# Two layers with attention and experts: norm roots on GpSimd, projections one chunk ahead, expert results numbered by partition

## The chip, the cores and the metric

One core of a Trainium2 chip. TensorE (PE) does matmuls, VectorE (DVE), ScalarE (ACT) and GpSimd (POOL) the elementwise work, SyncE (SP) issues most transfers. The metric is the time of one execution in microseconds (us), median of several runs.

## The reference

4096 tokens (16 sequences of 256), width 128. Layer 0: embedding with a convolution of three taps, a recurrent mixer, and a layer of experts (8 experts, 2 chosen per token, hidden 512). Layer 1, on which the change bears, is attention and experts:

```python
...
h = h + combine(expert_results, weights)       # end of layer 0
n = layernorm(h)                               # (x - mean) / sqrt(var + 1e-5)
q, k, v = n @ Wq + bq, n @ Wk + bk, n @ Wv + bv  # 8 heads of 16
o = softmax(q @ k.T / sqrt(16)) @ v            # within a sequence of 256
h = h + o @ Wo + bo
n = layernorm(h)                               # input of the router
h = h + experts(n)                             # 8 experts, 2 chosen, hidden 256
```

(This is a condensed form in words of code, not the source.)

## The kernel before

The residual h stays in SBUF, 32 tiles of 128 tokens. Work goes in 8 chunks of 4 tiles, that is 512 tokens or two sequences. Every engine has its own program, written out by hand in order; semaphores join them, and an instruction that waits holds all behind it on its engine. `after(engine, semaphore, n)` waits for n counts.

*Experts.* Routed rows are scattered to DRAM by GpSimd (`dispatch`, L584 to 602: per chunk four copies of token numbers, L593, and eight indirect DMAs, L595). SyncE loads them in slots (`ffn_sync`), TensorE computes, GpSimd scatters the results to `ybuf` by token number (L636). `collect` (L395) fetches `ybuf` back into `Y`, 512 bytes a token; `combine` (VectorE, L1218 to 1227) adds the two results, weighted, to h.

*Attention, chunk i.* The norm is made of `norm_stats` (VectorE, L990), `norm_root` (ScalarE square root, L696 to 699), `norm_finish` (VectorE reciprocal L1005, application L1009), `norm_pe` (TensorE transposes, L1424 to 1428, into bank 4) and `norm_evac` (ScalarE, L701 to 704). There are two of these a chunk: norm_F ahead of the projections and norm_R, of the finished chunk, ahead of the router. `project` (TensorE, L1654) makes queries and keys; `high` and `low` (ScalarE L839, VectorE L1277) write them as two fp16 parts to HL; `stack` on SyncE (L379 to 394) writes HL to DRAM and reads it back in twelve pieces (L391) into one of two buffers QK, when all scores of the chunk that last used it are done; L393 waits for that. `values` (TensorE, then VectorE L1284 with the bias) fills V32.

Per sequence n (two a chunk; b = 0 and 1, called first and second half) there are four passes p. In each TensorE makes `scores_k` of n, into banks 0 and 1, for ScalarE's `exponentials` (L850), and `scores_q` of sequence n + 1, into banks 2 and 3, for VectorE's `maxima` (L1292). Both pairs of banks are single: the next pass waits for the reader. After the passes come `weigh` (L1704), the transposed maxima (copied by ScalarE, L845), and, in the next half, `turn_sums`, `divide`, `turn_back`, `output` and `residual`.

What else stands in which pass of which half is written out in `chunk` of each engine (ScalarE L862, VectorE L1325, TensorE L1739): in chunk i, half 0, passes 0 and 1 project chunk i + 1, and its scores are first read in half 1, pass 0. Router, counts and `places` of chunk i - 1 close half 1 of chunk i, and GpSimd then dispatches it whole. Chunks 1 to 4 run in a loop of two chunks a turn, chunks 0, 5, 6 and 7 are written out.

## Time and profile before

| what | value |
|---|---|
| median of 3 runs | 1001.19 us (1001.06 to 1002.24) |
| the profiled execution, its own time | 997.39 us |
| its span | 995.6 us |
| mean granted TensorE clock | 0.826 |
| busy PE / DVE / ACT / POOL | 698.6 / 630.4 / 410.3 / 451.1 us |

The profiled execution is one run: every duration below is from it. Busy time of an engine is the union of its instructions. The granted clock is the share of full speed that TensorE was given: 1.0 is 2.4 GHz, 0.5 is 1.2 GHz. In a timeline row stand start, length, engine, line, operation, output<-input, count, and in brackets the idle time before it with what ended it. "PEld" is TensorE's weight load, "SPq" SyncE's queue.

### The profile page before, as it was taken

How to read it: one execution, taken by the hardware profiler on the slowest of the kernel's cores; microseconds unless marked ns; L12 is line 12 of the kernel's file. 1: busy time of each engine (PE TensorE's matmuls, PEld its weight loads, DVE VectorE, ACT ScalarE, POOL GpSimd, SP SyncE). 2: the span in 40 equal slices, each digit the busy share in tenths (PEclk: the TensorE clock that was granted, in tenths of full speed). 3: DMA queues.
4: the chain of work that ended last, by engine and by line, in shares of the span. 5: the costliest groups of instructions: out<-in, count | busy, mean ns of one | idle time of the engine just before them, and what ended most of it. 6: DMA issues, size and time to landing. Idle time of an engine off the chain costs nothing.

```text
span 995.6 us, 21127 instructions
## 1 busy us (share of the span) xinstructions
PE 698.6 (70%) x6030; PEld 522.0 (52%) x6031; DVE 630.4 (63%) x1718; ACT 410.3 (41%) x734; POOL 451.1 (45%) x629
## 2 busy tenths in 40 slices
PE   3999687768720599989972577888788851999800
PEld 2888455544410488878861244445454441888700
DVE  3457599737772377877654457677777643776616
ACT  1234433432240255555541246556665451555500
POOL 6783380005788177765550000321333244577740
PEclk9999999967855799999995567877787775999955
DMA  6599996041111423111105311211222001333236
GB/s 211 156 277 289 306 297 246 0 169 32 53 45 40 133 60 97 55 53 57 54 9 141 92 43 54 75 45 31 74 75 71 16 26 50 86 95 100 71 94 170
DMA packets 77618, 100.77 MB, mean 101 GB/s; under 512 B 10330, under 2 KB 62302, under 8 KB 76800
## 3 DMA queue, kind: packets, MB, share of 16 engines
q1 hardware_dynamic: 65872, 73.84, 25.2%
q0 software_dynamic: 11696, 26.32, 8.3%
q8 instruction: 25, 0.41, 0.2%
q14 instruction: 25, 0.20, 0.1%
HBM read 76.97 MB, written 59.05 MB: 137 GB/s over the span
## 4 chain that ended last, share of the span: by engine, by line
PE 51%; issue 12%; DVE 11%; POOL 10%; SPq 6%; DMA 5%; ACT 5%; DVEq 1%; POOLq 0%; ACTq 0%
PE PS L1395 39%; PE PS L1620 7%; POOL xbuf L595 7%; SPq L391 4%; DVE h L1224 3%; PE PS L1589 2%; POOL ybuf L636 2%; DVE early L1292 2%; DMA region<-stack_dram 2%; DVE xn L1009 1%; DMA ybuf<-work 1%; SPq L401 1%; PE PS L1428 1%; POOL xrow L593 1%; ACT work L850 1%
## 5 line engine op out<-in xcount | busy, mean ns | idle before, releaser
L636 POOL DMA_INDIRECT ybuf<-work x160 | 171.8, 1073 | 112.7 <-ACT work L817 67.9
L1395 PE MATMUL PS<-work,region 128*128 128x256 bf16 (+1 forms) x1472 | 164.2, 346 | 0.0
L595 POOL DMA_INDIRECT xbuf<-xrow,pos x128 | 128.4, 1003 | 40.9 <-POOL xrow L593 20.7
L804 ACT ACTIVATE work<-PS 128x512 f32<-128x512 f32 x120 | 71.6, 597 | 166.3 <-PE PS L1395 166.3
L1199 DVE TENSOR_TENSOR work<-work,PS 128x512 f32<-128x512 f32 x120 | 82.5, 688 | 64.5 <-PE PS L1395 54.3
L593 POOL COPY xrow<-cn 128x2 int32<-128x2 int32 x64 | 16.2, 253 | 231.8 <-DVE pos L1136 231.6
L1395 PEld LDWEIGHTS PS<-work,region 128*128 (+1 forms) x1472 | 108.0, 109 | 24.4 <-issue 10.0
L1395 PE MATMUL PS<-early 128*128 128x256 f32 x416 | 103.8, 393 | 11.2 <-ACT early L738 5.8
L1395 PE MATMUL PS<-region 48*128 48x256 f16 x512 | 70.8, 327 | 48.5 <-SPq L393 23.3
L1620 PE MATMUL PS<-region,work 128*128 x1440 | 101.4, 221 | 4.5 <-ACT work L817 3.6
L1292 DVE TENSOR_REDUCE early<-PS 128x4 f32<-128x1024 f32 x64 | 78.0, 1219 | 38.3 <-PE PS L1395 37.4
L1395 PEld LDWEIGHTS PS<-early 128*128 128x128 f32 x416 | 78.5, 195 | 32.3 <-ACT early L738 10.1
L1620 PEld LDWEIGHTS PS<-region,work 128*128 128x128 bf16 x1440 | 88.9, 98 | 11.5 <-issue 7.3
L1589 PE MATMUL PS<-idb,early 128*128 128x128 bf16 x320 | 31.9, 224 | 81.4 <-DMA early<-xbuf 46.9
L1204 DVE TENSOR_TENSOR work<-work 128x512 bf16<-128x512 f32 x120 | 87.3, 728 | 1.5 <-ACT work L808 1.4
L850 ACT ACTIVATE work<-PS 128x1024 f32<-128x1024 f32 x64 | 65.5, 1023 | 23.3 <-PE PS L1395 23.1
L808 ACT ACTIVATE work<-work 128x512 bf16<-128x512 f32 x120 | 74.7, 622 | 0.3 <-DVE work L1199 0.3
L1395 PEld LDWEIGHTS PS<-region 48*128 48x128 f16 x512 | 27.0, 107 | 84.6 <-DVE early L1292 27.6
L1185 DVE COPY work<-PS 128x512 bf16<-128x512 bf16 x80 | 33.6, 420 | 55.6 <-PE PS L1589 55.6
L1589 PEld LDWEIGHTS PS<-idb,early 128*128 128x128 bf16 x320 | 21.0, 99 | 85.1 <-issue 83.5
L1224 DVE SCALAR_TENSOR_TENSOR h<-region,wts,h (+1 forms) x128 | 37.3, 354 | 41.0 <-SPq L408 36.5
L1395 PE MATMUL PS<-work,xT 128*128 128x256 bf16 x480 | 60.4, 276 | 0.0
(300 smaller groups left out, 1221.8 us busy)
## 6 DMA issues: line engine op xcount, KB each, us to landing
xbuf<-blank SPq DMA_DIRECT2D x2, 16512.0 KB, 95.9
early<-xbuf SPq DMA_DIRECT2D x80, 129.0 KB
region<-ybuf SPq DMA_DIRECT2D x32, 256.0 KB, 4.7
region<-stack_dram SPq DMA_DIRECT2D x96, 64.0 KB
region<-w SPq DMA_DIRECT2D x2, 2048.0 KB, 44.7
stack_dram<-HL SPq DMA_DIRECT2D x16, 256.0 KB, 2.3
region<-w POOLq DMA_DIRECT2D x3, 1024.0 KB, 5.7
ybuf<-work POOLq DMA_INDIRECT x160
```

Source lines behind the costliest of these rows:

```text
L595: pool.indirect_dma_start(xbufs[layer], bass.IndirectOffsetOnAxis(ap=pos[:, t, k:k + 1], axis=0), xrb[:, t, :], None).then_inc(s_scat[2 if ...
L636: pool.indirect_dma_start(ybuf, bass.IndirectOffsetOnAxis(ap=dest[:, n, a:a + 1], axis=0), ysb[:, n % 4, a, :], None, bounds_check=2 * CAP ...
L804: act.activation(sg[:, j % 2, :], bank[2 * (j % 2)], ACT.Silu).then_inc(f_sg, 1)
L808: act.activation(hh[:, (j - 1) % 4, :, :].rearrange("p c n -> p (c n)"), h32[:, (j - 1) % 2, :], ACT.Copy).then_inc(f_hh, 1)
L850: act.activation(PT[:, p % 2, 4 * (p // 2):4 * (p // 2) + 4, :].rearrange("p s n -> p (s n)"), PS[:, 0:2, :].rearrange("p a n -> p (a n)") ...
L1199: dve.tensor_tensor(h32[:, j % 2, :], sg[:, j % 2, :], bank[2 * (j % 2) + 1], ALU.mult).then_inc(f_hm, 1)
L1204: dve.tensor_tensor(hl[:, (j - 1) % 4, :, :].rearrange("p c n -> p (c n)"), h32[:, (j - 1) % 2, :], hh[:, (j - 1) % 4, :, :].rearrange("p ...
L1224: last = dve.scalar_tensor_tensor(row, Y[:, ds(i * CH + j, 1), k, :].rearrange("p a f -> p (a f)"), wts[:, k, ds(i * CH + j, 1)], row, ALU ...
L1292: dve.tensor_reduce(nm[:, p // 2, 4 * (p % 2):4 * (p % 2) + 4], PS[:, 2:4, :].rearrange("p a (c n) -> p (a c) n", c=2), AX, ALU.max, negat ...
L1395: return pe.matmul(o, lhsT, rhs, start=first, stop=last)
L1589: last = pe.transpose(o[:, at:at + P], xs[:, j // per, t, a * P:(a + 1) * P], idb[:, :])
L1620: last = pe.matmul(bank[6 + m][:, tw], x[:, j % 4, c, tw], w, start=(q == c == t == 0 and w is w_hi and x is hh), stop=(q == per - 1 and c ...
```

## The change

Five things. (1) norm_root and norm_finish are replaced in the attention stage: GpSimd (`norm_scale`) adds epsilon, takes the power -0.5, refines it by one step, and forms the scale and the bias; ScalarE (`norm_apply`) applies them to h. The statistics stay on VectorE. (2) norm_F, projections and high and low parts run two chunks ahead of the exponentials instead of one, in half 0, passes 1 to 3, from a buffer of their own (xnF); `values` stays one chunk ahead, is copied by ScalarE, and its bias is multiplied by Wo once and added to the output's bias. (3) Count, `places` and the dispatch of a chunk come one chunk later, and the dispatch in two parts with a norm_scale between. (4) Loops of the stage are written out, and the maxima are written to both halves of their tile by one instruction, so the copy L1298 goes. (5) Token numbers in `ybuf` go by partition first (32 p + t instead of 128 t + p), so that a fetch of `collect` moves 2 KB in one piece for each partition.

```diff
@@ -394,11 +397,11 @@
 def collect(layer, store=False):
-    y = ybuf[0:2 * CAP].rearrange("(k t p) f -> k p t f", k=2, p=P)
+    y = ybuf[0:2 * CAP].rearrange("(k p t) f -> k p t f", k=2, p=P)
     def fetch(c):
         for k in range(2):
-            sp.dma_start(Y[:, c * CH:(c + 1) * CH, k, :], y[k, :, c * CH:(c + 1) * CH, :]
+            sp.dma_start(Y[:, k, c * CH:(c + 1) * CH, :], y[k, :, c * CH:(c + 1) * CH, :]
                          ).then_inc(s_res[c % 4], 16)
...
@@ -595,11 +598,11 @@
             pool.indirect_dma_start(xbufs[layer], bass.IndirectOffsetOnAxis(ap=pos[:, t, k:k + 1], axis=0),
                                     xrb[:, t, :], None).then_inc(s_scat[2 if k else (t - t0) // 2], 16)
-    rows(0, t0)
-    rows(0, t0 + 2)
-    for half in range(2):
-        pool.wait_ge(s_scat[half], 16 * 2 * (r + 1))
-        rows(1, t0 + 2 * half)
+    for k in choices:
+        for half in range(2):
+            if k:
+                pool.wait_ge(s_scat[half], 16 * 2 * (r + 1))
+            rows(k, t0 + 2 * half)
...
+def norm_scale(k, q):
+    after(pool, s_mv, k + 1)
+    v, y, t = rq[:, 0, :], rs[:, q, :], rq[:, 2, :]
+    link(pool.tensor_scalar(v, mv[:, q, :, 1], EPS, None, ALU.add))
+    link(pool.tensor_tensor(y, v, rq[:, 1, :], ALU.pow))
+    link(pool.tensor_tensor(t, y, y, ALU.mult))
+    link(pool.tensor_tensor(t, t, v, ALU.mult))
+    link(pool.tensor_scalar(t, t, -0.5, 1.5, ALU.mult, ALU.add))
+    link(pool.tensor_tensor(y, y, t, ALU.mult))
+    link(pool.tensor_tensor(t, mv[:, q, :, 0], y, ALU.mult))
+    pool.tensor_scalar(nb[:, q, :], t, -1.0, None, ALU.mult).then_inc(a_rs, 1)
+link(pool.memset(rq[:, 1, :], -0.5))
 for i in range(3):
+    norm_scale(norm_F(i), i % 2)
+for i in range(2):
     bias(i)
 for k in range(3):
     pool.wait_ge(s_scat[k], 8 * NT * (1 + k // 2))
 pool.wait_ge(s_zero[1], 16)
 for i in range(NC):
-    dispatch(1, i)
+    if i > 1:
+        dispatch(1, i - 2, (0,))
+    if i > 0:
+        norm_scale(norm_R(i - 1), 0)
+    if i > 1:
+        dispatch(1, i - 2, (1,))
+    if i + 2 < NC:
+        bias(i + 2)
     if i + 3 < NC:
-        bias(i + 3)
+        norm_scale(norm_F(i + 3), 1)
+dispatch(1, NC - 2, (0,))
+norm_scale(norm_R(NC - 1), 0)
+dispatch(1, NC - 2, (1,))
+dispatch(1, NC - 1)
 results(1)
...
+def values(i, buf):
+    after(act, a_v, i + 1)
+    after(act, a_pv, 4 * i - 4)
+    apart(act)
+    act.activation(V32[buf][:, :, :, 0:DH],
+                   bank[5][:, :].rearrange("p (t s e) -> p t s e", t=CH, s=H), ACT.Copy).then_inc(a_vs, 1)
...
+def norm_apply(k, i, q, lows):
+    after(act, a_rs, k - 2 * NC + 1)
+    after(act, s_xt, k)
+    after(act, s_lo, lows)
+    for j in range(CH):
+        row = h[:, ds(i * CH + j, 1), :].rearrange("p a f -> p (a f)")
+        last = act.activation(xn[:, j, :], row, ACT.Identity, bias=nb[:, q, j:j + 1],
+                              scale=rs[:, q, j:j + 1])
+    last.then_inc(s_xn, 1)
+def chunk(i, buf):
...
     more = not (isinstance(i, int) and i > NC - 3)
+    lows = NC if first else NC + i - 1
     for b in range(2):
         n = 2 * i + b
         if b or not first:
@@ -870,36 +920,37 @@
             exponentials(n, p)
             if p == 1 and (b or not first):
                 attended(n - 1)
-            if b == 0 and p < 2 and not last:
-                high(i + 1, p)
+            if b == 0 and p == 0 and not last:
+                values(i + 1, 1 - buf)
+            if b == 0 and p == 0 and more:
+                norm_apply(norm_F(i + 2), i + 2, 0 if first else 1, lows)
+            if b == 0 and p == 1 and more:
+                norm_evac(norm_F(i + 2), xnF[:, :], bank[4])
+            if b == 0 and p > 1 and more:
+                high(i + 2, p - 2)
+            if b == 1 and p == 0 and not first:
+                norm_apply(norm_R(i - 1), i - 1, 0, lows)
             if b == 1 and p == 1 and not first:
                 norm_evac(norm_R(i - 1), xnT[:, :], bank[4])
                 route_act(norm_R(i - 1), i - 1)
-            if b == 1 and p == 2 and more:
-                norm_root(norm_F(i + 2), 1)
         if not (b and last):
             maxima(n + 1)
-        if b == 0 and not first:
-            norm_root(norm_R(i - 1))
-        if b == 1 and more:
-            norm_evac(norm_F(i + 2), xnT[:, :], bank[4])
-norm_root(norm_F(0))
-norm_root(norm_F(1), 1)
-norm_evac(norm_F(0), xnT[:, :], bank[4])
+norm_apply(norm_F(0), 0, 0, NC)
+norm_evac(norm_F(0), xnF[:, :], bank[4])
 for w in range(2):
     high(0, w)
-norm_evac(norm_F(1), xnT[:, :], bank[4])
...
-    chunk(2 * b + 1)
-    chunk(2 * b + 2)
-for i in range(NC - 3, NC):
-    chunk(i)
+for i in range(NC):
+    chunk(i, i % 2)
 sums(2 * NC - 1)
 attended(2 * NC - 1)
-norm_root(norm_R(NC - 1))
...
@@ -1222,7 +1273,7 @@
         for j in range(CH):
             row = h[:, ds(i * CH + j, 1), :].rearrange("p a f -> p (a f)")
             last = dve.scalar_tensor_tensor(
-                row, Y[:, ds(i * CH + j, 1), k, :].rearrange("p a f -> p (a f)"),
+                row, Y[:, k, ds(i * CH + j, 1), :].rearrange("p a f -> p (a f)"),
                 wts[:, k, ds(i * CH + j, 1)], row, ALU.mult, ALU.add)
         last.then_inc(s_comb, 1)
...
-    apart(dve)
-    dve.tensor_tensor(V32[buf][:, :, :, 0:DH], bank[5][:, :].rearrange("p (t s e) -> p t s e", t=CH, s=H),
-                      rows_sb[:, 0, :].rearrange("p (s e) -> p s e", s=H).unsqueeze(1).to_broadcast(
-                          [P, CH, H, DH]), ALU.add).then_inc(a_vs, 1)
 def maxima(n, p):
     after(dve, a_sc, 4 * n + p + 1)
     after(dve, a_ntr, n)
-    dve.tensor_reduce(nm[:, p // 2, 4 * (p % 2):4 * (p % 2) + 4],
-                      PS[:, 2:4, :].rearrange("p a (c n) -> p (a c) n", c=2),
+    rows_ = nm[:, p // 2, :].rearrange("p (a h) -> p a h", a=2)[:, :, 2 * (p % 2):2 * (p % 2) + 2]
+    dve.tensor_reduce(rows_, PS[:, 2:4, :].rearrange("p a (c n) -> p a c n", c=2),
                       AX, ALU.max, negate=True).then_inc(a_mx, 1)
-def maxima_twice(n):
-    after(dve, a_mx, 5 * n + 4)
-    dve.tensor_copy(nm[:, :, QB:QB + H], nm[:, :, 0:H]).then_inc(a_mx, 1)
 def divide(n):
...
-def norm_attended(i, finish=True):
+def norm_attended(i):
     after(dve, s_h3, 2 * i + 2)
+    after(dve, s_xn, norm_R(i - 1) + 1 if i else norm_F(2) + 1)
     norm_stats(norm_R(i), rows(i))
-    if finish:
-        finish_attended(i)
-def finish_attended(i):
-    after(dve, s_lo, NC + i)
-    norm_finish(norm_R(i), rows(i))
+def routed_attended(i):
+    low_parts(i + NC, i)
+    route_dve(i + NC, i)
+    choices(i + NC)
 def chunk(i, buf):
-    first, last = isinstance(i, int) and i == 0, isinstance(i, int) and i == NC - 1
-    more = not (isinstance(i, int) and i > NC - 3)
+    first, last, more = i == 0, i == NC - 1, i < NC - 2
     for b in range(2):
         n = 2 * i + b
         for p in range(4):
             if not (b and last):
                 maxima(n + 1, p)
-            if p == 0 and b == 1 and not first:
-                finish_attended(i - 1)
             if p == 0 and (b or not first):
                 divide(n - 1)
-            if b == 0 and p < 2 and not last:
-                low(i + 1, p)
+            if b == 0 and p == 0 and i > 1:
+                places(i + NC - 2, i - 2)
             if p == 2 and (b or not first):
                 residual(n - 1, i + b - 1, 1 - b)
-            if p == 2 and b == 1 and not first:
-                low_parts(i + NC - 1, i - 1)
-            if p == 1 and b == 1 and more:
-                combine(i + 2, i + 2)
-                norm_stats(norm_F(i + 2), rows(i + 2), 1)
-            if p == 3 and b == 1 and more:
-                after(dve, s_lo, NC + i)
-                norm_finish(norm_F(i + 2), rows(i + 2), 1)
-        if not (b and last):
-            maxima_twice(n + 1)
-        if b == 0 and not last:
-            values(i + 1, 1 - buf)
-        if b == 0 and not first:
-            norm_attended(i - 1, False)
-        if b == 1 and not first:
-            route_dve(i + NC - 1, i - 1)
-            choices(i + NC - 1)
-            places(i + NC - 1, i - 1)
+            if b == 0 and p > 1 and more:
+                low(i + 2, p - 2)
+            if b == 0 and p == 3 and not first:
+                norm_attended(i - 1)
+            if b == 1 and p == 1 and i + 3 < NC:
+                combine(i + 3, i + 3)
+            if b == 1 and p == 2 and i + 3 < NC:
+                after(dve, s_xn, norm_F(i + 2) + 1)
+                norm_stats(norm_F(i + 3), rows(i + 3), 1)
+            if b == 1 and p == 3 and not first:
+                routed_attended(i - 1)
+    if last:
+        places(i + NC - 1, i - 1)
+after(dve, a_bv, 1)
+dve.tensor_tensor(rows_sb[:, 1, :], rows_sb[:, 1, :], bank[2][:, 0:P], ALU.add)
 combine(0, 0)
 norm_stats(norm_F(0), rows(0))
-after(dve, s_lo, NC)
-norm_finish(norm_F(0), rows(0))
 combine(1, 1)
 norm_stats(norm_F(1), rows(1), 1)
 for w in range(2):
     low(0, w)
-norm_finish(norm_F(1), rows(1), 1)
-values(0, 0)
 for p in range(4):
...
-chunk(0, 0)
-with dve.Fori(0, (NC - 4) // 2) as b:
-    chunk(2 * b + 1, 1)
-    chunk(2 * b + 2, 0)
-for i in range(NC - 3, NC):
+    if p < 2:
+        low(1, p)
+combine(2, 2)
+after(dve, s_xn, norm_F(0) + 1)
+norm_stats(norm_F(2), rows(2))
+for i in range(NC):
     chunk(i, i % 2)
...
-        after(pe, s_qp, NC if isinstance(i, int) and i == 0 else NC + i - 2)
         after(pe, a_vs, i)
-    mm(bank[4 + w][:, :], wqk_sb[:, w, :], xnT[:, :], True, True).then_inc(a_qk, 1)
+    mm(bank[4 + w][:, :], wqk_sb[:, w, :], xnF[:, :], True, True).then_inc(a_qk, 1)
 def values(i):
+    after(pe, s_xev, norm_F(i) + 1)
     after(pe, a_lo, 2 * i + 2)
+    after(pe, s_qp, NC if isinstance(i, int) and i < 2 else NC + i - 2)
     for j in range(CH):
-        last = mm(bank[5][:, j * P:(j + 1) * P], xnT[:, j * P:(j + 1) * P], wv_sb, True, True)
+        last = mm(bank[5][:, j * P:(j + 1) * P], xnF[:, j * P:(j + 1) * P], wv_sb, True, True)
     last.then_inc(a_v, 1)
+def norm_chunk(k, projected):
+    after(pe, a_lo, projected)
+    norm_pe(k, bank[4])
 def stack(buf, which, g, par, b, at, w):
     return QK[buf][QB * par:QB * par + 3 * DH, 4 * which + g, b * T + at:b * T + at + w]
 def scores_q(n, buf, b, p):
-    after(pe, a_mx, 5 * n + p)
+    after(pe, a_mx, 4 * n + p)
...
-                norm_pe(norm_R(i - 1), bank[4])
+            if b == 0 and p == 0 and i > 1:
+                count_pe(i + NC - 2)
+            if b == 0 and p == 0 and not end:
+                values(i + 1)
             if p == 1 and (b or not first):
                 turn_back(n - 1)
+            if b == 0 and p == 1 and more:
+                norm_chunk(norm_F(i + 2), 2 * i + 3)
             if p == 2 and (b or not first):
                 output(n - 1)
-            if b == 1 and p == 3 and not first:
+            if b == 0 and p > 1 and more:
+                project(i + 2, p - 2)
+            if b == 1 and p == 1 and not first:
+                norm_chunk(norm_R(i - 1), 2 * i + 5 if more else 2 * NC)
+            if b == 1 and p == 2 and not first:
+                after(pe, a_lo, 2 * i + 6 if more else 2 * NC)
                 route_pe(norm_R(i - 1), i + NC - 1, 1)
         weigh(n, i, buf, b, 0)
         if not (b and end):
             maxima(n + 1)
-        if b == 0 and not end:
-            values(i + 1)
-        if b == 1 and not (isinstance(i, int) and i > NC - 3):
-            norm_pe(norm_F(i + 2), bank[4])
         weigh(n, i, buf, b, 1)
-        if b == 1 and not first:
-            count_pe(i + NC - 1)
+    if end:
+        count_pe(i + NC - 1)
+mm(bank[2][:, 0:P], rows_sb[:, 0, :], wo_sb, True, True).then_inc(a_bv, 1)
...
@@ -1859,8 +1894,8 @@
 arrays["wqk"], arrays["bqk"] = wqk, bqk
 arrays["wvo"] = np.stack([a["L1_attn_Wv"][order].transpose(1, 0, 2).reshape(P, P),
                   a["L1_attn_Wo"].reshape(H, DH, P)[order].reshape(P, P)], 1)
-arrays["rows"] = np.ascontiguousarray(np.broadcast_to(
-np.stack([a["L1_attn_bv"][order].reshape(P), a["L1_attn_bo"]]), (P, 2, P)))
+arrays["rows"] = np.stack([np.broadcast_to(a["L1_attn_bv"][order].reshape(P, 1), (P, P)),
...
```

## Rows read from the trace of the kernel before

**Rows 1.** Windows by stage, the attention stage: us, busy of each engine, granted clock, DMA.
```profile
563.00:807.00 244.00, 196.32 (x1687) 114.63 (x1687) 166.23 (x497) 140.85 (x184) 58.71 (x78) 0.76 0.17 52
```

**Rows 2.** Timeline of ScalarE, 556 to 830 us: the copy of the transposed maxima.
```profile
562.96 0.38 ACT L845 ACTIVATE early<-PS 128x256 f16<-128x256 f32 x1 [6.32 <-PE PS L1687]
...
593.13 0.38 ACT L845 ACTIVATE early<-PS 128x256 f16<-128x256 f32 x1 [2.55 <-PE PS L1687]
...
691.56 0.38 ACT L845 ACTIVATE early<-PS 128x256 f16<-128x256 f32 x1 [3.46 <-PE PS L1687]
...
703.57 0.38 ACT L845 ACTIVATE early<-PS 128x256 f16<-128x256 f32 x1 [1.71 <-PE PS L1687]
...
722.89 0.38 ACT L845 ACTIVATE early<-PS 128x256 f16<-128x256 f32 x1 [3.46 <-PE PS L1687]
...
785.85 0.38 ACT L845 ACTIVATE early<-PS 128x256 f16<-128x256 f32 x1 [3.69 <-PE PS L1687]
...
796.40 0.39 ACT L845 ACTIVATE early<-PS 128x256 f16<-128x256 f32 x1 [1.33 <-PE PS L1687]
```

**Rows 3.** Waits of 563 to 807 us: us in total, times, longest.
```profile
PE PS L1395 <- SPq L393: 17.5, 7, 3.0
```

**Rows 4.** The chain of waits, 655 to 722 us: start, length, what.
```profile
669.50 0.45 SPq L391
...
674.29 2.26 DMA region<-stack_dram
```

**Rows 5.** Windows of chunk 3 and of an earlier stage: us, busy, granted clock, DMA.
```profile
662.00:674.00 12.00, 10.30 (x106) 5.77 (x104) 8.84 (x17) 7.44 (x10) 8.05 (x12) 1.00 0.41 123
674.00:679.00 5.00, 2.09 (x28) 1.25 (x26) 2.90 (x13) 3.09 (x4) 1.75 (x2) 0.99 0.24 74
679.00:692.00 13.00, 11.30 (x73) 7.34 (x68) 11.80 (x49) 7.60 (x10) 0.00 (x0) 0.50 0.00 0
...
175.00:200.00 25.00, 18.35 (x72) 12.54 (x70) 18.04 (x16) 11.32 (x29) 0.00 (x0) 1.00 0.00 0
```

**Rows 6.** Groups by form, 563 to 807 us: count, busy, mean ns, idle before.
```profile
L1292 DVE TENSOR_REDUCE early<-PS 128x4 f32<-128x1024 f32 x60 | 73.1, 1218 | 30.6 <-PE PS L1395 29.7 <-issue 0.7
...
L699 ACT ACT_TABLE_LOAD x13 | 16.7, 1283 | 0.2
...
L1428 PE MATMUL PS<-sh_sb,xn 128*128 128x128 f32 x52 | 14.0, 424 | 1.9 <-DVE xn L1009 1.9
...
L1009 DVE TENSOR_SCALAR xn<-h,mv,rs 128x128 f32 x32 | 8.9, 343 | 0.9
```

**Rows 7.** Groups by form, ScalarE, whole run.
```profile
L759 ACT ACTIVATE GH<-PS 128x128 f32<-128x128 f32 x1 | 0.3, 273 | 0.0
```

**Rows 8.** Timeline of GpSimd and VectorE, 46 to 52 and 110 to 134 us.
```profile
48.73 0.59 POOL L486 TENSOR_TENSOR s_<-s_ 128x1 f32<-128x1 f32 x1
...
49.39 0.19 POOL L487 TENSOR_TENSOR s_<-s_ 128x1 f32<-128x1 f32 x1
...
117.86 2.29 DVE L1072 TENSOR_TENSOR_SCAN work<-ttmp,work 128x1024 f32<-128x1024 f32 x1
117.95 2.18 POOL L540 TENSOR_TENSOR s_<-s_ 128x1 f32<-128x1 f32 x1
```

**Rows 9.** Timeline of GpSimd, 800 to 846 us: the last chunk's scatters.
```profile
826.49 0.19 POOL L593 COPY xrow<-cn 128x2 int32<-128x2 int32 x1 [2.73 <-DVE pos L1136]
...
836.98 0.96 POOL L595 DMA_INDIRECT xbuf<-xrow,pos  x1 [0.30 <-issue]
```

**Rows 10.** Timeline of VectorE and ScalarE, 524 to 565 us: start of the stage.
```profile
528.53 2.31 DVE L1224 SCALAR_TENSOR_TENSOR h<-region,wts,h 128x128 f32<-128x128 f32 x8 [11.66 <-SPq L408]
...
540.48 0.58 ACT L704 ACTIVATE xnT<-PS 128x512 f32<-128x512 f32 x1
```

**Rows 11.** DMA issues: KB each, median us to landing.
```profile
region<-ybuf SPq DMA_DIRECT2D x32, 256.0 KB, 4.7
...
out<-h SPq DMA_DIRECT2D x8, 256.0 KB, 2.3
```

54 lines of the change are left out of this document (25 added, 29 removed).

## The prediction

> **What bounds the kernel now.** I read the busy time by stage first. The reader is to see that the attention stage from its first exponentials lasts 244 us, that TensorE is busy for 196.3 of them, and that its granted clock there is only 0.76 of full speed [rows 1]. A busy TensorE at a low clock is not a full TensorE: the question is why the clock falls. Next I read when the transposed maxima of each sequence are copied (line 845, once a sequence, two sequences to a chunk), which gives the length of every chunk [rows 2]: chunk 0 takes 30.2 us, chunks 1 to 4 together 129.8 (32.4 each), chunks 5 and 6 together 63.0. Chunk 4 shows the shape of all: its first half takes 12.0 us (691.56 to 703.57), its second 19.3 (to 722.89).
>
> Then the waits: TensorE stood still seven times, 17.5 us in all and 3.0 at the longest, for the semaphore behind line 393, the stack of queries and keys [rows 3]. In the chain of waits this is the hand-over of each chunk: projection, high and low part, twelve issues of about 0.47 us on SyncE, and 2.26 us of landing, in the end awaited by the second half's scores [rows 4]. The windows of chunk 3 show what follows: TensorE at clock 1.00 with 10.3 of 12 us busy before the wait, 2.1 of 5 us busy in it, and then 13 us at clock 0.50, busy for 11.3 of them [rows 5]. So one late transfer (and, right behind it, the table change of ScalarE) costs its own 2 to 3 us and then halves the clock (2.4 to 1.2 GHz) for the rest of the chunk. This is what bounds the stage.
>
> **The change, part by part.** *Projections one chunk ahead.* The stack of chunk i+2 is written in chunk i. Its read-in waits until chunk i's scores are done, since it reuses their buffer. The twelve issues (5.7 us) and 2.3 us of landing [rows 4] then start about 3 us before chunk i+1 and end some 5 us into it; the scores that read it start about 13 us into it. The wait at line 393 goes, with about 8 us to spare; next late is the norm that I come to now.
>
> *Roots on GpSimd.* ScalarE loses 13 square roots with a table load of 1.283 us each, and the load back to the exponential behind them [rows 6], about 5 us a chunk, some of it on the path, since TensorE waits for the exponentials. VectorE loses two reciprocals, the two applications of the norm (eight instructions of 0.34 us that overlap, 1.1 us for four [rows 6]), the values (0.7 us) and the doubled maxima, about 3.7 us a chunk. GpSimd gains eight chained instructions for each norm. Seven are ordinary ones of 0.19 us, 0.28 with the semaphore between them (the row behind the power starts 0.66 us after it, its own 0.59 and 0.08 more); the power took 0.59 us on one element a partition [rows 8]. Here it has four: the lower bound is 0.6 us, the upper, if all its extra time is paid per element, 0.19 + 4 x 0.40 = 1.8. I take 1.2, the middle, since no row with four is there. One norm_scale is then 7 x 0.28 + 1.2 = 3.2 us, between 2.6 and 3.8. A GpSimd instruction beside VectorE's work can be far longer: one of 128x1 took 2.18 us beside a scan of 2.29 [rows 8]. In the attention most of VectorE's time is maxima, read from PSUM, so I add this only at the start of the stage.
>
> The Trainium skill ("GPSIMD Engine Reference", Specifications) says that GpSimd shares its SBUF interface with VectorE and contends with instructions of two SBUF inputs. The trace agrees, by the 2.18 us just named. By that rule alone the move to GpSimd is a risk; it is the last rival below.
>
> ScalarE gains the application: four instructions of 128x128 with a scale and a bias from memory. A plain 128x128 took 0.27 us [rows 7]; the pointers add a little each, so 0.36, and 1.1 to 1.4 us for four. It also gains the values, 0.6 us, and stays at about 17 us a chunk, far under its length. The Trainium skill ("ScalarE: Activation LUTs", What ACT_TABLE_LOAD costs) puts a switch at about 2.66 us with its drain. In this trace the exponential starts 1.29 us after its load does, so the sum goes by 1.28; by the page's figure the same removal would be worth up to twice as much of ScalarE's time.
>
> *The length of a chunk.* First half: 12.4 us as the mean of the looped first halves, nearly at full clock (12.0 in rows 2). Added are the transposes of the norm (four of 0.42, about 1.0 in a row) and the count, moved here from the second half: 13.8 us. Second half: VectorE was busy 2.9 + 11.8 us in 674 to 692 [rows 5]; its instructions there sum to about 16, as neighbours overlap. Less 4.0 that leave or move (statistics, two applications, two reciprocals, the copy) it has about 12.3 us, with four maxima of 1.22 [rows 6] among them. TensorE needs the 10.6 us of the last chunk's first half (785.85 to 796.40 in rows 2), less 1.0 for that half's start at low clock, 1.9 for transposes and routing, and about 1 us of waiting for the root: laid out by hand, statistics end at 14.0 us of the chunk, GpSimd is done at 17.2, ScalarE at 18.3, where TensorE would be ready at 17.4. That is 12.3 and 12.5 before any waiting of one for the other; I take 13.2. A steady chunk is then 27.0 us, if the clock holds.
>
> *The sum*, against the profiled execution of 997.4 us (span 995.6):
> Chunks 1 to 4: 129.8 - 108.0 = 21.8 less. Chunks 5 and 6: chunk 5 has no combine in its second half, 26.0; chunk 6 has no projection, 10.6 + 1.1 for the values + 12.1 = 23.8; 63.0 - 49.8 = 13.2 less. Chunk 0 starts at the low clock either way: 30.2 - 27.7 = 2.5 less. Last chunk: two table loads go, the wait for the root comes, 0.6 less.
> Start of the stage: before, the first copy of the transposes (540.48 in rows 10) stood behind the second square root on ScalarE, about 3.6 us late. After, it stands behind its own chunk alone, but with the root 3.2 us, stretched by the combine (2.31 us for eight, all inputs in SBUF [rows 10]) beside it: 2.0 less.
> Behind the stage: GpSimd runs in order. The last root now stands behind four scatters of chunk 6, and that chunk's other four ahead of chunk 7's eight, which take 11.5 us from 826.49 to 837.95 [rows 9]. It starts about 1.0 us late behind them, takes 3.2 us where the square root and the reciprocal, its table loaded ahead, took about 0.6, and is applied 0.2 us slower: 3.8 us. Chunk 6's own places come about 1.7 us earlier, as its routing moved up a pass: 2.1 more.
> Numbering by partition: fetches of the results go from pieces of 512 bytes to 2 KB. A fetch of 256 KB takes 4.7 us to land among others, a store of the same size 2.3 [rows 11]. Only the first fetch of each of the two collections is on a path; behind it VectorE sets the pace. The gain is between -1 (a worse order of addresses) and 2 x 2.0. The bytes are the same and the small pieces are landed in a steady stream, so I take the value near no change, 1.0 in all.
> The maxima copy, unrolled loops (VectorE's register steps of about 0.1 us ahead of each combine) are inside the chunks' numbers. The product for the bias, one matmul and one addition, is hidden by the first fetch (6 us); without that cover it would cost about 1.
> Sum: 21.8 + 13.2 + 2.5 + 0.6 + 2.0 - 2.1 + 1.0 = 39.0 us less: 958.4 for the profiled execution, and against the median of 1001.2, which lies 3.8 above it, 962.2 us.
>
> **The rivals.** *The clock falls all the same.* Between the second half's first and second pass TensorE now waits for the root through GpSimd and ScalarE. With a power of 1.8 us its idle time there is near 2 us, no less than the waits that took the clock down in rows 5. Against it: between 175 and 200 us TensorE was busy for 18.35 of 25 us in short gaps and kept 1.00 [rows 5]. If it falls in each chunk, the rest of the second half (5.5 us of matmuls at full speed) takes up to twice as long, less the waits that this fills: 2.5 us a chunk, over 6.5 chunks 16: 978.
>
> *The better end.* The power costs 0.6, a first half stays at 12.4, the fetches gain 4: 0.6 + 1.0 us a chunk and 3 more, 13 in all: 949.
>
> *The wait only moves.* If the chunk stays at 32 us because VectorE, then ScalarE in order behind the norm, take the stack's place, only the start and the loads at the end are won: 999 to 1001. VectorE's sum of about 24 us a chunk speaks against it.
>
> *Slower: GpSimd's root.* Its place is ScalarE's norm_apply in the second half, with the remaining exponentials, and so TensorE, queued behind. It decides from a norm_scale of 3.2 + 3.4 = 6.6 us on, if the clock falls too (39 - 16 = 23 us, over 6.5 chunks 3.4 to 3.5). If all eight steps lay beside a two-input VectorE instruction of 1.2 us, it would be 9.8 us: 6.6 a chunk, 43 in all: 962 + 43 + 16 = 1021. This is the Trainium skill's rule of the shared interface at its worst. Against it: what VectorE runs there is maxima and the division, both from PSUM.
>
> That the change doesn't do what it says I exclude but for the order: the stack's buffer is free in time only if SyncE isn't late.
>
> **How the numbers follow.** Forecast (clock holds) 0.54, its own range 954 to 971 (roots of 2.6 to 3.8 us, first half 13 to 14.5, fetches -1 to 4). Clock falls 0.27 (972 to 985). Better end 0.06. Only moves 0.04. Slower 0.09. What a measurement of this kernel can tell from no change is 0.2%, 2 us. The range 947 to 985 leaves out the last two and the ends. Faster 0.87, same 0.04, slower 0.09.
>
> **What would show it.** The wait behind line 393 gone from the list; no table load between exponentials; GpSimd's eight steps of the norm at 2.6 to 3.8 us; chunks of 27 us by the copy of the maxima; a granted clock above 0.95 in the stage. Wrong if the clock stays under 0.85 (then 978), if ScalarE waits over 3 us a chunk for GpSimd, or if the read-in of the stack is still awaited.

## The result, and the profile after

The changed kernel takes 984.37 us (979.35 to 987.43, four runs), the kernel before 1001.12 (1000.45 to 1002.24, four runs) beside it: a ratio of 0.9834, 95% interval 0.9806 to 0.9862. It is faster by 16.8 us. The prediction said 962.2 and 39 us less; the direction was right, but the gain is 16.8 of the 39 us. 984.4 lies inside the range, by 0.6 us.

The profiled execution is the one of 987.4 us (span 985.6), against 997.4 (995.6) before. First the transposed maxima's copies, once a sequence, from ScalarE's timeline (start, length, line, and in brackets the idle time ahead); they answer to [rows 2]:

```profile
565.30 0.38 ACT L875 ACTIVATE early<-PS 128x256 f16<-128x256 f32 x1 [6.96 <-PE PS L1720]
...
593.07 0.38 ACT L875 ACTIVATE early<-PS 128x256 f16<-128x256 f32 x1 [3.89 <-PE PS L1720]
...
683.08 0.38 ACT L875 ACTIVATE early<-PS 128x256 f16<-128x256 f32 x1 [1.89 <-PE PS L1720]
...
697.66 0.38 ACT L875 ACTIVATE early<-PS 128x256 f16<-128x256 f32 x1 [0.70 <-PE PS L1720]
...
712.95 0.38 ACT L875 ACTIVATE early<-PS 128x256 f16<-128x256 f32 x1 [1.89 <-PE PS L1720]
...
772.07 0.38 ACT L875 ACTIVATE early<-PS 128x256 f16<-128x256 f32 x1 [1.89 <-PE PS L1720]
...
782.26 0.38 ACT L875 ACTIVATE early<-PS 128x256 f16<-128x256 f32 x1 [1.25 <-PE PS L1720]
```

Chunk 0 takes 27.8 us. Chunks 1 to 4 (593.07 to 712.95) take 119.9, or 29.97 each, where 27.0 were forecast. Chunks 5 and 6 (to 772.07) take 59.1 (forecast 49.8). Chunk 4 again shows the shape: its first half is 14.6 us (12.0 before), its second 15.3 (19.3 before).

The windows of the stage and of that chunk (the first two lines by TensorE alone: window, length, busy, granted clock, DMA; the others PE, PEld, DVE, ACT, POOL, then the clock), for [rows 1] and [rows 5]:

```profile
565.00:772.00 207.00, 169.40 (x1513) 0.80 0.18 56
593.00:713.00 120.00, 98.25 (x895) 0.83 0.18 56
...
686.00:698.00 12.00, 9.19 (x99) 5.56 (x99) 7.62 (x16) 7.66 (x14) 4.38 (x6) 1.00 0.20 65
698.00:702.00 4.00, 3.32 (x42) 1.81 (x34) 3.41 (x11) 1.58 (x3) 2.29 (x8) 1.00 0.20 66
702.00:704.00 2.00, 0.00 (x0) 0.02 (x1) 1.97 (x7) 1.73 (x5) 1.51 (x3) 1.00 0.00 0
704.00:713.00 9.00, 8.75 (x62) 5.70 (x66) 5.67 (x20) 4.08 (x7) 7.38 (x13) 0.53 0.19 60
```

The picture of [rows 5] is back with another cause: full clock until 702, two microseconds in which TensorE does nothing, then 9 us at about half speed (1.2 instead of 2.4 GHz) with the engine busy all the time. The clock of the stage rose only from 0.76 to 0.80. The list of waits (total, times, longest), 565 to 790 us, names the two things that TensorE now stands still for; the stack's semaphore of [rows 3] is no longer in its list:

```profile
PE PS L1455 <- issue: 22.6, 13, 2.6
...
ACT xn L907 <- POOL nb L668: 14.0, 8, 2.0
...
PE PS L1422 <- DVE cnt L1179: 7.1, 5, 1.6
```

The first is the transposes of a norm, waiting for their input. GpSimd's timeline and ScalarE's show what makes them late in chunk 4:

```profile
699.14 0.24 POOL L661 TENSOR_SCALAR rq<-mv 128x4 f32<-128x4 f32 x1 [4.64 <-DVE mv L1050]
699.46 1.05 POOL L662 TENSOR_TENSOR rs<-rq 128x4 f32<-128x4 f32 x1
...
702.00 0.23 POOL L668 TENSOR_SCALAR nb<-rq 128x4 f32<-128x4 f32 x1
```

```profile
702.27 1.65 ACT L907 ACTIVATE xn<-h,nb,rs 128x128 f32<-128x128 f32 x4 [1.99 <-POOL nb L668]
```

```profile
701.36 0.44 PE L1763 MATMUL PS<-sh_sb,work 128*128 128x128 f32 x2 [0.19 <-DVE work L1344]
704.01 0.63 PE L1455 MATMUL PS<-sh_sb,xn 128*128 128x128 f32 x4 [2.22 <-issue]
```

The root takes 3.1 us on GpSimd (the power 1.05), its application 1.65 on ScalarE, and TensorE, in order, stands for 2.22. The last of the three waits stands nowhere in the list of the kernel before: the product for the values writes the bank in which the counting of the places stands, and the count was moved to just ahead of it, so the values wait until VectorE has read it, 1.3 to 1.6 us in each first half from chunk 2 on. Behind them the transposes of the next chunk's norm wait again, for ScalarE's application:

```profile
687.70 1.13 PE L1422 MATMUL PS<-early,xnF 128*128 128x128 f32 x8 [1.34 <-DVE cnt L1179]
691.20 0.63 PE L1455 MATMUL PS<-sh_sb,xn 128*128 128x128 f32 x4 [1.23 <-issue]
```

The profiled pair by the prediction's terms (us less; measured is the difference of the two profiles, each term rounded):

| term | forecast | measured |
|---|---|---|
| chunks 1 to 4 | 21.8 | 9.9 |
| chunks 5 and 6 | 13.2 | 3.8 |
| chunk 0, last chunk's first half | 3.1 | 2.8 |
| start of the stage, from first addition | 2.0 | 0.3 |
| results' fetches | 1.0 | 3.7 |
| behind the stage | -2.1 | -4.9 |
| second FFN | 0 | -0.8 |
| ahead of the stage | 0 | -4.9 |
| sum | 39.0 | 10.0 |

The last line before the sum is chance: the first fetch of the results starts at 522.5 us before and at 527.4 after, in code that the change doesn't touch, and over all the profiles of this study it starts between 520.5 and 527.5, whatever was changed (at 526.5 in the kernel before with the new numbering alone). The profiled execution after is also the slowest of its four. The medians, 16.8 apart, are the better measure.

### The profile page after: what moved, and what is told of

It is laid out like the page before. It is cut to its first block, busy times and chain, and to the rows that moved or that the text cites. A ratio compares the mean times of both kernels' runs of the same rounds, so it can differ in the third digit from the quotient of the medians.

```text
span 985.6 us, 20800 instructions
## 1 busy us (share of the span) xinstructions
PE 691.9 (70%) x6032; PEld 521.1 (53%) x6033; DVE 604.9 (61%) x1615; ACT 397.0 (40%) x761; POOL 497.1 (50%) x758
## 4 chain that ended last, share of the span: by engine, by line
PE 55%; issue 12%; DVE 11%; POOL 10%; ACT 6%; DMA 4%; SPq 2%; DVEq 1%; POOLq 0%; ACTq 0%
PE PS L1422 44%; PE PS L1647 7%; POOL xbuf L598 5%; DVE early L1336 3%; POOL ybuf L639 2%; PE PS L1616 2%; DVE h L1275 2%; ACT xn L907 2%; DMA ybuf<-work 1%; ACT work L880 1%; PE PS L1455 1%; DVE st L1045 1%; POOL xrow L596 1%; DMA early<-xbuf 1%; ACT early L775 1%
## 5 line engine op out<-in xcount | busy, mean ns | idle before, releaser
L598 POOL DMA_INDIRECT xbuf<-xrow,pos x128 | 132.4, 1034 | 41.9 <-POOL xrow L596 21.4
L1422 PEld LDWEIGHTS PS<-work,region 128*128 (+1 forms) x1472 | 108.0, 109 | 30.3 <-issue 12.1
L1647 PEld LDWEIGHTS PS<-region,work 128*128 128x128 bf16 x1440 | 88.8, 98 | 12.4 <-issue 8.5
L1422 PE MATMUL PS<-region 48*128 48x256 f16 x512 | 67.1, 317 | 15.7 <-DVE early L1336 6.3
L1455 PE MATMUL PS<-sh_sb,xn 128*128 128x128 f32 x128 | 24.6, 325 | 62.2 <-ACT xn L907 27.9
L1275 DVE SCALAR_TENSOR_TENSOR h<-region,wts,h 128x128 f32<-128x128 f32 (+1 forms) x128 | 37.3, 353 | 36.3 <-SPq L411 33.1
```

Source lines behind the costliest of these rows:

```text
L598: pool.indirect_dma_start(xbufs[layer], bass.IndirectOffsetOnAxis(ap=pos[:, t, k:k + 1], axis=0), xrb[:, t, :], None).then_inc(s_scat[2 if ...
L1275: last = dve.scalar_tensor_tensor(row, Y[:, k, ds(i * CH + j, 1), :].rearrange("p a f -> p (a f)"), wts[:, k, ds(i * CH + j, 1)], row, ALU ...
L1422: return pe.matmul(o, lhsT, rhs, start=first, stop=last)
L1647: last = pe.matmul(bank[6 + m][:, tw], x[:, j % 4, c, tw], w, start=(q == c == t == 0 and w is w_hi and x is hh), stop=(q == per - 1 and c ...
```

## The experiments

Two theories were set against each other. The first: TensorE's idle gaps take the clock down, and the rest of each half is paid at the low clock. The second: a chunk is bound by its chain through VectorE, ScalarE and GpSimd, and the low clock is only its shadow. Differences below are of medians against the changed kernel's 984.4. The runs stood on different chips, on which the kernel before took 1000.4 to 1002.7 us; taken from the ratios to before (given in brackets), the differences come out up to 2.7 us larger or smaller.

**The changed kernel again.** No edit.

> The changed kernel once more, unaltered, to have it beside the others on one chip and to see how far its profile repeats. Both theories: 980 to 988 us; chunks 1 to 4 (copies of the transposed maxima) together 119 to 121 us with one fall of the clock in each. The first fetch of the results began 4.9 us later than in the profile of before, in code that the change does not touch: if that is chance, it begins between 522 and 529 us here and moves from run to run; if the change caused it, it is at 527 again and before's stays at 522.5.

Measured: 983.85 us (ratio to before 0.984, 0.9801 to 0.9878); chunks 1 to 4 took 120.1 us, and the first fetch started at 527.5. The gain and the falls of the clock repeat; that the fetch's start is chance rests on the runs below.

**The wait filled.** On TensorE, ahead of the transposes of the router norm:

```diff
-            def norm_chunk(k, projected):
+            def norm_chunk(k, projected, fill=0):
                 after(pe, a_lo, projected)
+                for _ in range(fill):
+                    after(pe, s_xev, k)
+                    mm(bank[4][:, :], wqk_sb[:, 0, :], xnF[:, :], True, True)
                 norm_pe(k, bank[4])
...
-                            norm_chunk(norm_R(i - 1), 2 * i + 5 if more else 2 * NC)
+                            norm_chunk(norm_R(i - 1), 2 * i + 5 if more else 2 * NC, 2)
```

> Two matmuls whose result nobody reads are put where TensorE waits 2.2 us for the router norm of the second half (about 0.95 us each at full speed), so the wait is filled and nothing else is touched. Theory 1 (the idle gap takes the clock down and the rest of the second half is paid at half speed): the granted clock of the stage rises from 0.80 to 0.93 or more, chunks 1 to 4 take 27.0 to 28.0 us each instead of 29.97, and the time falls by 10 to 16 us against the unaltered changed kernel. Theory 2 (the chunk is bound by the chain through VectorE, ScalarE and GpSimd; the low clock is only its shadow): the clock may rise but the chunks stay at 29.5 to 30.5 us and the time within 3 us.

Measured: 967.36 us (0.9686, 0.9656 to 0.9715), 17.0 less by medians and 14.8 by the ratios. Chunks 1 to 4 took 28.9, 30.2, 28.1 and 27.2; the clock over them rose from 0.83 to 0.90, which is less than the 0.93 expected. Added work that nobody reads made the kernel faster: the first theory holds, and the second falls for this wait. With 28.6 on average the chunks stay above the forecast's 28.0, since first halves still fell (to 0.72 and 0.70 in those of chunks 1 and 2), which pointed to the other wait.

**The norm later.** The application on ScalarE one pass later, the transposes to the third pass, the routing to the fourth:

```diff
-                        if b == 1 and p == 0 and not first:
+                        if b == 1 and p == 1 and not first:
                             norm_apply(norm_R(i - 1), i - 1, 0, lows)
...
-                        if b == 1 and p == 1 and not first:
+                        if b == 1 and p == 2 and not first:
                             norm_evac(norm_R(i - 1), xnT[:, :], bank[4])
...
-                        if b == 1 and p == 1 and not first:
+                        if b == 1 and p == 2 and not first:
                             norm_chunk(norm_R(i - 1), 2 * i + 5 if more else 2 * NC)
-                        if b == 1 and p == 2 and not first:
+                        if b == 1 and p == 3 and not first:
```

> Only the router norm of the second half is moved one pass later: its application on ScalarE behind the second exponentials, its transposes on TensorE to the third pass, the routing to the fourth. The root is then done before anyone waits for it. Theory 1: TensorE's 2.2 us gap goes, the clock of the stage is 0.93 or more, chunks 27.0 to 28.0 us, 10 to 16 us less than the unaltered changed kernel. Theory 2: VectorE's routing, which now comes about 3 us later, holds up the next half's first division by as much, chunks 29.5 to 31 us, time between 3 us less and 8 us more. A third reading, that the gap only moves (TensorE then waits for ScalarE's copies in the last pass), gives chunks of 29 to 30 us and the clock under 0.85 with the fall 3 us later.

Measured: 962.15 us (0.9625, 0.9593 to 0.9657), 22.2 less, more than the 10 to 16 of the first theory; chunks 1 to 4 took 109.9 us, 27.5 each. The windows of chunk 3's two halves and of chunk 4's second:

```profile
648.00:662.00 14.00, 11.20 (x122) 6.79 (x114) 9.26 (x30) 8.67 (x15) 6.47 (x13) 0.98 0.21 68
662.00:674.00 12.00, 10.08 (x109) 5.97 (x112) 11.20 (x33) 7.78 (x14) 8.40 (x16) 0.93 0.28 81
...
689.00:701.00 12.00, 10.08 (x110) 5.97 (x106) 11.20 (x33) 7.71 (x13) 8.13 (x15) 0.94 0.31 87
```

Second halves of chunks 3 and 4 now take 11.8 us with the clock at 0.93. VectorE, at 11.2 of 12 us busy, fills them. The gap did not move elsewhere in the half: ahead of the transposes 0.43 us are left of 2.22. The deep falls that are left are in first halves (0.72 in chunk 2, 0.83 in chunk 4).

**The values later.** The product for the values to the second pass of the first half, on TensorE and on ScalarE (TensorE's part is shown):

```diff
-                        if b == 0 and p == 0 and not end:
-                            values(i + 1)
                         if p == 1 and (b or not first):
                             turn_back(n - 1)
+                        if b == 0 and p == 1 and not end:
+                            values(i + 1)
```

> Against the unaltered changed kernel only the product for the values (and its copy on ScalarE) is moved from the first pass of a chunk's first half to the second, so TensorE no longer stands behind the counting of the places (7.1 us in five waits, up to 1.6). Theory 1 as it now stands (the gap for the root in the second half is what costs; this smaller one costs its own length and at times a fall of the clock): 3 to 8 us less. If only the gap at the root matters: within 2 us. If the values become late for the weighing: 2 to 5 us more.

Measured: 965.95 us (0.9654, 0.9621 to 0.9687), 18.4 less, more than twice the highest reading. TensorE's timeline says why (chunk 4): the product no longer waits, and the transposes behind it, for which it now fills the time, don't either, where 1.34 and 1.23 us stood.

```profile
673.78 1.13 PE L1422 MATMUL PS<-early,xnF 128*128 128x128 f32 x8
674.74 0.60 PE L1455 MATMUL PS<-sh_sb,xn 128*128 128x128 f32 x4
...
687.23 1.09 PE L1455 MATMUL PS<-sh_sb,xn 128*128 128x128 f32 x4 [2.22 <-issue]
```

The root's 2.22 us in the second half stays. The mirror image of the run before it, chunk 3 by half:

```profile
643.00:654.00 11.00, 10.81 (x126) 6.63 (x120) 8.99 (x26) 8.70 (x16) 4.38 (x6) 1.00 0.29 85
654.00:669.00 15.00, 12.31 (x104) 7.82 (x96) 10.99 (x34) 7.70 (x13) 10.94 (x22) 0.69 0.17 56
```

First halves run in 11.2 to 11.5 us from chunk 2 on (14.0 to 16.1 in the changed kernel), second halves stay at 0.69 and 15.5 us.

**Both waits filled, none removed.** The filled router norm as above, and ahead of the values:

```diff
+                        if b == 0 and p == 0 and i > 1 and not end:
+                            for _ in range(2):
+                                mm(bank[4][:, :], wqk_sb[:, 0, :], xnF[:, :], True, True)
```

> The changed kernel with all its waits in place, but two unread matmuls at each of the two: at the root's (as in the run with one place filled, 967.4 us) and at the one where the values stand behind the counting of the places. If the clock is all that the waits cost: both halves at 0.93 or more, chunks 26 to 27 us, 945 to 956 us, though every wait is as long as it was. If the waits' own lengths matter as much: 958 to 966. If the extra matmuls delay the work: above 967.

Measured: 961.35 us (0.9586, 0.9562 to 0.9609), 23.0 less. TensorE's windows (first the stage, then chunks 1 to 4), and the copies of chunk 4:

```profile
562.00:748.00 186.00, 160.63 (x1562) 0.94 0.21 63
590.00:698.00 108.00, 93.73 (x924) 0.99 0.21 62
```

```profile
670.78 0.38 ACT L875 ACTIVATE early<-PS 128x256 f16<-128x256 f32 x1 [1.53 <-PE PS L1723]
685.35 0.38 ACT L875 ACTIVATE early<-PS 128x256 f16<-128x256 f32 x1 [0.70 <-PE PS L1723]
697.99 0.38 ACT L875 ACTIVATE early<-PS 128x256 f16<-128x256 f32 x1 [1.53 <-PE PS L1723]
```

With the clock held at 0.99, and every engine still waiting for its inputs as in the changed kernel, a chunk is 27.2 us (14.6 and 12.6), chunks 1 to 4 take 107.5, chunks 5 and 6 49.8. That is the time of the second reading with the clock of the first: the clock is worth at least 23 us, and the waits' own lengths are still in. It is "at least" because the two matmuls ahead of the values take 2 us where the wait was 1.3 to 1.6: in the changed kernel the first half of chunk 3, which kept the full clock (1.00 from 653.60 to 667.64 us) with both its waits, took 14.0 us and not 14.6.

**Both moved.** The later norm and the later values together.

> The later router norm (962.2 us, chunks 1 to 4 109.9) and the later values together. In the run with the later norm alone the first halves still fell to clocks of 0.74 to 0.86 and TensorE waited 6.9 us in five waits for the counting. If these waits cause the falls that are left: clock of the stage 0.93 or more, chunks 26.0 to 26.8 us, 952 to 958 us. If they only cost their own length: 956 to 960. If something else fills them: 960 to 964.

Measured: 945.59 us (945.28 to 946.84; 0.9441, 0.9411 to 0.9470), 38.8 less, below every reading. The halves of chunk 3, from the copies:

```profile
640.65 0.38 ACT L875 ACTIVATE early<-PS 128x256 f16<-128x256 f32 x1 [2.96 <-PE PS L1720]
652.45 0.38 ACT L875 ACTIVATE early<-PS 128x256 f16<-128x256 f32 x1 [0.70 <-PE PS L1720]
664.50 0.38 ACT L875 ACTIVATE early<-PS 128x256 f16<-128x256 f32 x1 [2.94 <-PE PS L1720]
```

A chunk takes 23.8 us, 11.8 and 12.0, at a clock of 0.93 (chunk 4 the same). The halves of chunks 1 to 4, summed from the copies of each version, part the two losses:

| version | four first halves | four second halves |
|---|---|---|
| changed | 61.1 | 58.8 |
| changed, second profile | 58.9 | 61.2 |
| one wait filled | 63.9 | 50.5 |
| both filled | 57.0 | 50.5 |
| norm later | 60.4 | 49.6 |
| values later | 46.1 | 61.2 |
| both moved | 47.5 | 49.1 |

Each row is one profile, and the two of the changed kernel, alike in their sum, show that 2 us can change sides. In second halves nearly everything lost was the clock: holding it wins 8.3 us (10.7 against the second profile), taking the wait away as well 1.4 more. In first halves holding the clock wins 4.1 (1.9 against the second profile), and moving the values wins 9.5 more. Some 1.6 of these 9.5 (0.5 in each of chunks 2 to 4) are the unread matmuls' own time, by the 14.0 us above; about 8, or 2 a chunk, are left for the 1.3 and 1.2 us of the two gaps. So both theories hold a share. Of the 38.8 us in all, 23.0 come when the clock holds though TensorE's work is no less late, and 15.8 more when the waits go and with them the unread matmuls.

**The root shorter.** Without the refinement step of the power's result (which this run leaves out of the computation), four GpSimd instructions fewer:

```diff
-                link(pool.tensor_tensor(t, y, y, ALU.mult))
-                link(pool.tensor_tensor(t, t, v, ALU.mult))
-                link(pool.tensor_scalar(t, t, -0.5, 1.5, ALU.mult, ALU.add))
-                link(pool.tensor_tensor(y, y, t, ALU.mult))
```

> The changed kernel with the root shortened by its refinement step (four of the eight GpSimd instructions, about 1.1 us; that refinement of the power's result is left out of the computation). TensorE's gap goes from 2.2 to about 1.1 us. If a gap of that size still takes the clock down, or the cost is in proportion: 3 to 8 us less than the changed kernel. If the shorter gap spares the fall: 10 to 18 us less, second halves at a clock of 0.93 or more. If the chain through GpSimd isn't the bound: within 2 us.

Measured: 962.94 us (0.9631, 0.9589 to 0.9674), 21.4 less for 1.1 us taken off each root, past the highest reading. Its windows show no clean boundary:

```profile
601.00:612.00 11.00, 8.30 (x100) 5.41 (x92) 10.20 (x31) 7.30 (x13) 4.18 (x7) 1.00 0.14 44
...
628.00:640.00 12.00, 9.30 (x114) 6.00 (x117) 11.19 (x34) 7.86 (x14) 8.46 (x13) 1.00 0.16 51
...
656.00:670.00 14.00, 12.20 (x110) 7.69 (x114) 11.73 (x38) 7.72 (x14) 9.63 (x15) 0.76 0.21 64
...
684.00:698.00 14.00, 12.21 (x112) 7.73 (x115) 11.38 (x38) 7.99 (x14) 9.24 (x15) 0.76 0.19 59
```

These are four second halves, and TensorE's gap is the same in all, 1.06 to 1.09 us: two keep the full clock (11.5 us), two fall to 0.76 (13.6). The length of the gap alone does not decide; what else does was not found.

**The root twice.** The eight steps computed twice over in each norm.

> The changed kernel with the root on GpSimd computed twice over (3.1 us becomes about 6.2, the price that the prediction's slower rival starts from; the result is the same). The prediction's arithmetic, with the clock fallen anyway: the extra 3.1 us in 6.5 second halves and about 6 us at the two ends, 26 us more than the changed kernel, 1010 us and slower than before. If part of it lies in slack or the low clock has nothing more to lose: 10 to 18 us more, 994 to 1002. If the root is not what the second half waits for: under 8 us more.

Measured: 1015.64 us (1.014, 1.0093 to 1.0188), 31.3 more where the arithmetic gave 26, slower than the kernel before. Chunks 2 to 4 take 34.2 us each, and TensorE's wait for the transposes' input, 22.6 us in the changed kernel, becomes

```profile
PE PS L1463 <- issue: 41.0, 12, 6.3
```

The prediction's slower rival is thus a real mechanism, and its price per microsecond of root was somewhat low; what didn't happen is the long root.

**Roots back on ScalarE and VectorE.** Square root with its table changes, reciprocal, minus mean times root; all else as changed (VectorE's new part is shown):

```diff
+            def root_finish(k, q=0):
+                after(dve, s_sd, k + 1)
+                dve.reciprocal(rs[:, q, :], sd[:, q, :]).then_inc(s_rs, 1)
+                after(dve, s_rs, k + 1)
+                dve.scalar_tensor_tensor(nb[:, q, :], mv[:, q, :, 0], -1.0, rs[:, q, :], ALU.mult, ALU.mult
+                                         ).then_inc(a_rs, 1)
```

> The changed kernel with the roots back on ScalarE (square root, with the two changes of table) and VectorE (reciprocal and minus mean times root); projections a chunk ahead, the application on ScalarE and the numbering stay. It prices the roots on GpSimd by themselves. If the roots on GpSimd carried the gain (table changes of 1.28 us, four a chunk, in the path of the exponentials): chunks of 31.5 to 33.5 us and 993 to 1003 us in all. If the projections a chunk ahead carried it: chunks 29 to 30.5 us and 980 to 988. If GpSimd's chain is a loss (its 3.1 us cost the clock, which the quicker root on the other two would not): chunks below 29 and under 978.

Measured: 991.71 us (0.988, 0.9832 to 0.9928), between the first two readings; chunks 30.3, 34.7, 31.2 and 31.7 us, clock 0.75. The root on GpSimd is worth about 7 us of the 16.8 by medians and 4.6 by the ratios, but the two intervals overlap, so the share is rough. The quicker root did take the gap ahead of the transposes in second halves from 2.2 us to 0.4 or less, yet the clock fell all the same: TensorE now waited for the exponentials, which stand behind the table changes. From 560 to 750 us the list of waits has (in the changed kernel, from 565 to 790, 5.2 us in 20 waits, the longest 0.3):

```profile
PE PS L1437 <- ACT work L872: 11.9, 13, 1.8
```

The third reading, that GpSimd's root is itself a loss, is excluded.

**The numbering alone**, on the kernel before (in part; the layout of Y changes with it):

```diff
-                y = ybuf[0:2 * CAP].rearrange("(k t p) f -> k p t f", k=2, p=P)
+                y = ybuf[0:2 * CAP].rearrange("(k p t) f -> k p t f", k=2, p=P)
...
-    token = P * np.arange(NT)[None, None, :] + np.arange(P)[:, None, None]
+    token = np.arange(NT)[None, None, :] + NT * np.arange(P)[:, None, None]
```

> The kernel before with the numbering by partition alone (fetches of results in pieces of 2 KB instead of 512 bytes). The prediction's value: 1.0 us less than before in all, bounds 1 more to 4 less. What the pair of profiles suggests: the first fetch to the first addition shrinks from 6.0 to 3.8 us in the attention and the collection at the end by 1.5, so 3.7 us less. If the pieces do not matter and the shorter waits came from elsewhere: within 1 us of before.

Measured: 998.31 us (0.997, 0.9941 to 1.0), 2.1 less than its neighbour; from the total alone it could be nothing. The chain of waits is plainer. Before (SyncE's issues, then the first addition), and then with the new numbering:

```profile
522.54 0.38 SPq L401
...
524.61 1.06 SPq L401
...
526.26 1.43 SPq L401
...
528.53 1.15 DVE h L1224 x4
```

```profile
526.47 0.35 SPq L401
...
529.71 0.43 SPq L401
...
530.24 1.15 DVE h L1224 x4
```

First fetch to first addition: 5.99 us before, 3.77 here, as in the changed kernel. The eight issues on SyncE take 0.38 to 1.43 us each with pieces of 512 bytes; with 2 KB the first takes 0.35 and the others 0.42 or 0.43.

**Behind the stage.** GpSimd's last root put ahead of the last chunk but one's scatters, on the version with both moved; and then also four issues instead of eight ahead of SyncE's first signal.

```diff
-            dispatch(1, NC - 2, (0,))
             norm_scale(norm_R(NC - 1), 0)
-            dispatch(1, NC - 2, (1,))
+            dispatch(1, NC - 2)
...
-                for c in range(4):
+                for c in range(2):
                     fetch(c)
...
+                    if c == 0:
+                        fetch(2)
+                        fetch(3)
```

> The version with the later router norm and the later values (945.6 us) with GpSimd's last root put ahead of the last chunk but one's scatters. It prices the prediction's term for the work behind the stage. In the profile of that version the root starts at 763.0 us, behind four scatters from 757.3 on, and its input was ready by about 758. Expected: 3 to 4.5 us less, 941 to 943. If the scatters are on the same path (they then end 3 us later and hold up the last eight): within 1.5 us.

> The same, and SyncE issues two chunks' fetches of results (four transfers) instead of four chunks' (eight) ahead of the first signal. In the profile of the changed kernel the first addition starts 3.77 us after the first fetch, which is eight issues of 0.47 us, and not the landing. If the issues are what it waits for: the first addition about 2.7 to 3.2 us after the first fetch, in both collections, 1 to 2 us less than with the tail's order alone. If the landing is: no difference, within 0.5 us.

Measured: 944.78 us (0.9421, 0.9404 to 0.9438) and 945.78 (0.9436, 0.9418 to 0.9453): neither is to be told from 945.6. The root did start earlier (18.2 us after the last copy instead of 21.5), but all sixteen scatters then came back to back behind it, about 1.4 us each, where 4.0 us of idle time had stood ahead of the last eight: the scatters are the bound there, as the second reading said. In the profile of the first of the two versions the clock also fell in the first halves of chunks 1 and 2 (14.4 and 14.7 us at 0.69, against 12.1 and 11.8 with both moved), though TensorE's program is the same: such falls vary from run to run. Of the fetch, the chain now names the landing,

```profile
522.75 0.35 SPq L404
523.15 3.34 DMA region<-ybuf
526.55 1.15 DVE h L1277 x4
```

and 3.80 us are left of 3.77: issues and landing lay side by side, and taking the one away uncovers the other. In the collection at the end the chain of the changed kernel names the landing already (3.56 us).

## What the prediction had right, and the step that failed

*Right: what bounded the kernel, and what the stack's move does.* The wait of [rows 3] is gone, only one table load is left in the stage, at its start, and the low clock was the cost, as the first part said. *Right: the length of a chunk at full clock.* The version with both waits filled is nearest to the forecast's case, and it gives 961.4 us for 962.2, 107.5 for 108.0 in chunks 1 to 4, 49.8 for 49.8 in chunks 5 and 6. That it agrees so closely is luck: the halves are 14.6 and 12.6 for 13.8 and 13.2, so two errors of 0.6 to 0.8 cancel, and its profiled execution, the one that the sum was made for, takes 961.7 for 958.4. (The mean of the four looped first halves before, from which the 13.8 starts, was 12.6 and not 12.4.) Chunk 0 was 27.8 for 27.7.

*Failed: "if the clock holds", at 0.54 the likeliest case.* It fell in every second half from chunk 1 to 4 (0.87, 0.77, 0.70 and 0.73). The rival with the fallen clock had 0.27 and gave 978. The step that was mis-sized stands in the second half's sum: "about 1 us of waiting for the root". It was 2.2. The root alone was well estimated, 3.1 us for 3.2 and its power 1.05 for 1.2; but the rival tied a gap of 2 us to a power of 1.8. The rest came from the two ends: in chunk 4 TensorE was ready 2.8 us behind the end of the statistics (699.04 to 701.80), for 3.4 forecast, and the application took 1.65 us for the 1.1 counted. The evidence used against the fall, the stretch of short gaps at full clock in [rows 5], was beside the point: the wait to compare with was the one of [rows 3], 2.5 us on average, which the same [rows 5] show taking the clock down.

*Missed altogether, and put at nothing: the count in front of the values.* The sum charged the moved count with its matmuls alone. The values behind it in the same bank wait for VectorE to read it, a wait that the change adds and that no rival had, and moving them is worth 18 us. It hid in the first half's 13.8, which was meant as full TensorE time and came out near (14.0 at full clock in chunk 3) for the wrong reason; without the waits that half is 11.8.

The rival's price was 2.5 us a chunk for one fall in the second half. Measured, the clock costs (119.9 - 107.5) / 4 = 3.1, of which 2.1 (8.3 / 4) lie in the second half and 1.0 in the first (2.7 and 0.5 by the second profile). So that rival is what happened in second halves, and beside it stood a wait in first halves that it did not have; the time came out 6.4 us above its 978.

*Behind the stage* 4.9 us more for 2.1. The root stood 2.2 us behind scatters (1.0 forecast), from the chain:

```profile
803.33 0.96 POOL xbuf L598
804.37 0.25 POOL rq L661
...
807.50 1.66 ACT xn L907 x4
```

and the 1.7 us credited for the earlier places of the last chunk but one did not exist: its scatters began 15.7 us behind the last copy, for 15.2 before. The last norm's statistics were no help either, 19.9 us behind the last copy for 20.1. *Start of the stage* 0.3 for 2.0: the projection came 1.2 us sooner, and one read-in issue of 1.63 us instead of 0.43 took that back. *Numbering* 3.7 for 1.0, inside its bounds, because the price was taken from landings, and the path before ran through SyncE's issues in both collections.

Of the slower rival's mechanism, the Trainium skill ("GPSIMD Engine Reference", Specifications) says that GpSimd shares its SBUF interface with VectorE. Where the first norm's root runs beside the combine, the power takes 1.27 us instead of 1.05 and the first step 0.43 instead of 0.24. The trace agrees, and it is 0.5 us in a root of 3.5: small, as forecast for all but the start.

## What to carry to other kernels

Where TensorE works in order at full clock, price a wait of 1 to 2 us at its length and, beside it, at what may follow at half speed; here three gaps a chunk, 4.8 us of 30, cost 39 us of 984. Issuing the waiting work one pass later won these 39, and filling the gaps with unread matmuls more than half. When a change moves work, list who shares its buffer or its bank behind it: a moved count in front of an unmoved product cost about as much as the original change won. And where two things end side by side (issues and landing, root and scatters), an experiment that removes one shows the other, and no gain.
